# Block-sparse attention on one core: row maxima handed over by groups of heads, three work banks, scores in a ring of three banks by head

### What is the reference?

```python
q = heads(hidden_states @ Wq.T + bq)        # k, v alike; hidden_states = layernorm(x)
def attend(qx, kx, vx):
    scores = jnp.einsum('bhqd,bhkd->bhqk', qx, kx) * scale
    return jnp.einsum('bhqk,bhkd->bhqd', jax.nn.softmax(scores, axis=-1), vx)
first_ctx = attend(qb[:, :, 0], k, v)[:, :, None]
...
inner = jnp.einsum('bhlqd,bhlkd->bhlqk', mq, exp_k) * scale
first_band = jnp.einsum('bhlqd,bhkd->bhlqk', mq, kb[:, :, 0]) * scale
last_band = jnp.einsum('bhlqd,bhkd->bhlqk', mq, kb[:, :, -1]) * scale
aw = jax.nn.softmax(jnp.concatenate([first_band, inner, last_band], axis=-1), axis=-1)
...
x = x + _L0_attn_ref(_layernorm(x, axis=-1), ...)     # then cross-attention and experts
```

### What was edited?

The 72 slots of a unit go by groups of four heads, 36 for each. A unit now finds 24 of its own slots in its first 6 steps (4 a step) and 48 of the next unit's in the other 12, so the last unit has slots in its first 6 steps and the first stage does 48 alone. The maxima of each group are negated, turned and written by four DMAs separately: the second group at step 6 of its own unit, the first at step 15 of the unit before. The work banks are three, in turn; the scores have the other three of the six, one head each in a ring, and the exponential runs by head, four instructions at a step and not two. Two slots stand between the scores of the two pairs. In the last unit, from step 6 on, scores and exponentials go by two-bank pairs as before. A bank in the cross-attention's preparation moves too.

```diff
 SCALE = HEAD_DIM ** -0.5
 SHIFT = 64.0
 MAX_SLOTS = HH * STEPS
-R0_MAX, R1_MAX = MAX_SLOTS // 2, MAX_SLOTS // 2
-R0_FIRST, R0_ROUND = R0_MAX + 1, R0_MAX + 5
+GROUP_SLOTS = MAX_SLOTS // 2
+PER_STEP = MAX_SLOTS // UNIT_STEPS
+FIRST_SLOTS, TURN_FIRST = GROUP_SLOTS + 12, GROUP_SLOTS + 4
+OWN_STEPS = (MAX_SLOTS - FIRST_SLOTS) // PER_STEP
+WORK_BANKS, SCORE_BANKS = 3, 3
+R0_FIRST, R0_ROUND = FIRST_SLOTS // WORK_BANKS + 1, MAX_SLOTS // WORK_BANKS + 6
 R0_BEFORE = R0_FIRST - 2
-R1_ROUND = R1_MAX
+R1_FIRST, R1_ROUND = FIRST_SLOTS // WORK_BANKS, MAX_SLOTS // WORK_BANKS
...
-OUT_AT = UNIT_STEPS - 2
-PRIOR_OUT_AT = 2
-SHIFT_AT = UNIT_STEPS - 3
-
-PER_STEP = [4 if q - PRIOR_OUT_AT in (0, 1) else 5 for q in range(SHIFT_AT)]
-TAKEN_BY = [min(sum(PER_STEP[:q]), MAX_SLOTS) for q in range(UNIT_STEPS + 2)]
-assert TAKEN_BY[SHIFT_AT] == MAX_SLOTS
+PRIOR_OUT_AT, OUT_AT = 2, STEPS + 2
+SHIFT_AT = {0: UNIT_STEPS - 3, 1: OWN_STEPS}
 ALL_TILES = BATCH * TILES
...
 def max_part(i):
     pair, j = divmod(i, 2 * STEPS)
-    return (pair, j // 2, j % 2, j % 2) if j < 4 else (pair, j - 2, None, j % 2)
+    return (pair, j // 2, j % 2, i % WORK_BANKS) if j < 4 else (pair, j - 2, None, i % WORK_BANKS)
+
+
+def slots_of(q):
+    return range(FIRST_SLOTS + PER_STEP * q - (MAX_SLOTS if q >= OWN_STEPS else 0), FIRST_SLOTS + PER_STEP * (q + 1) - (MAX_SLOTS if q >= OWN_STEPS else 0))
 def work0_uses(ahead, what, j=0):
     def maxima(step):
-
...
@@ -105,9 +115,10 @@
         stats, stats3 = sb("stats", [P, HALF, 6]), sb("stats3", [P, HALF, 6])
         var_eps, var_eps3, halves_neg = (sb(name, [P, HALF]) for name in ("var_eps", "var_eps3", "halves_neg"))
         ps = ctx.enter_context(nc.psum_tensor("banks", [P, 8, 512], f32))
-        ST = [ps[:, 0:2, :], ps[:, 2:4, :]]
+        ST = [ps[:, i, :] for i in range(SCORE_BANKS)]
+        WIDE = [ps[:, 0:2, :], ps[:, 2:4, :]]
         PO = ps[:, 4:6, :]
-        WORK = [ps[:, 6, :], ps[:, 7, :]]
+        WORK = [ps[:, i, :] for i in (6, 7, 3)]
         mv2, rs2 = sb("mv2", [P, HALF, 2]), sb("rs2", [P, HALF])
...
@@ -376,15 +387,14 @@
                 rsqrt(b, 0)
                 rsqrt(b, 1)
-            def shift_rows(b, hf, first=None):
-
-                R = 2 * b + hf - 1
-                wait_apart(pool, work_used[0], R0_BEFORE + R0_ROUND * R + work0_uses(True, "shift") if first is None else R0_FIRST)
+            def shift_rows(b, hf, g, used):
+
+                wait_apart(pool, work_used[0], used)
                 for part in range(2):
                     for e in range(2):
                         row = 64 * e + ROWS + part
-                        pool.dma_start(Qst[hf][row:row + 1, e, :, :].rearrange("o j (s q) -> o (j s) q", q=BLOCK),
-                                       mT[hf][64 * part:64 * part + 64, 64 * e:64 * e + 64]).then_inc(m_in[hf], 16)
+                        pool.dma_start(Qst[hf][row:row + 1, e, 2 * g:2 * g + 2, :].rearrange("o j (s q) -> o (j s) q", q=BLOCK),
+                                       mT[hf][g][32 * part:32 * part + 32, 64 * e:64 * e + 64]).then_inc(m_in[hf][g], 16)
...
@@ -396,13 +406,14 @@
                 before = R0_BEFORE + R0_ROUND * (2 * b + hf)
                 if prior:
                     add_group(*prior, 1, [before + work0_uses(ahead, "prior_out1", j) for j in range(2)])
+                shift_rows(b, hf, 1, before + work0_uses(ahead, "shift1"))
+                add_group(b, hf, 0, [before + work0_uses(ahead, "out0", j) for j in range(2)])
                 if ahead:
-                    shift_rows(*ahead)
-                add_group(b, hf, 0, [before + work0_uses(ahead, "out0", j) for j in range(2)])
-                if not ahead:
+                    shift_rows(*ahead, 0, before + work0_uses(ahead, "shift0"))
+                else:
                     add_group(b, hf, 1, [before + work0_uses(ahead, "out1", j) for j in range(2)])
-            rounds(pool, lambda: shift_rows(0, 0, first=True), unit)
+            rounds(pool, lambda: shift_rows(0, 0, 0, -(-TURN_FIRST // WORK_BANKS) + 1), unit)
...
@@ -725,21 +736,24 @@
                 col = BLOCKS_OF_64 + of if piece else of
                 nc.vector.tensor_reduce(mx[:, pair, col:col + 1], WORK[r][:, 0:width], AX.X, ALU.max).then_inc(work_used[r], 1)
-            def shift(uses, b, hf):
-                n = 2 * b + hf
-
-                dve.wait_ge(work_used[0], uses.base[0] + uses.n[0])
-                dve.wait_ge(work_used[1], uses.base[1] + uses.n[1])
-                nc.vector.tensor_tensor(mx[:, :, 0:2], mx[:, :, 0:2], mx[:, :, BLOCKS_OF_64:BLOCKS_OF_64 + 2], ALU.max).then_inc(dve_step, 1)
+            def negate(uses, b, hf, g):
+                n = 2 * (2 * b + hf) + g
+                of = mx[:, 2 * g:2 * g + 2, :]
+
+                for r in range(WORK_BANKS):
+                    dve.wait_ge(work_used[r], uses.base[r] + uses.n[r])
+                nc.vector.tensor_tensor(of[:, :, 0:2], of[:, :, 0:2], of[:, :, BLOCKS_OF_64:BLOCKS_OF_64 + 2], ALU.max).then_inc(dve_step, 1)
                 dve.wait_ge(dve_step, 3 * n + 1)
-                hi, lo = (mm[:, 64 * k:64 * k + 64].rearrange("p (j s) -> p j s", s=BLOCKS_OF_64) for k in range(2))
-                nc.vector.tensor_scalar(hi, mx[:, :, 0:BLOCKS_OF_64], -1.0 / SHIFT, None, ALU.mult).then_inc(dve_step, 1)
+                hi, lo = (mm[:, g, 32 * k:32 * k + 32].rearrange("p (j s) -> p j s", s=BLOCKS_OF_64) for k in range(2))
+                nc.vector.tensor_scalar(hi, of[:, :, 0:BLOCKS_OF_64], -1.0 / SHIFT, None, ALU.mult).then_inc(dve_step, 1)
                 dve.wait_ge(dve_step, 3 * n + 2)
-                nc.vector.scalar_tensor_tensor(out=lo, in0=mx[:, :, 0:BLOCKS_OF_64], scalar=-1.0 / SHIFT, in1=hi,
+                nc.vector.scalar_tensor_tensor(out=lo, in0=of[:, :, 0:BLOCKS_OF_64], scalar=-1.0 / SHIFT, in1=hi,
                                                op0=ALU.mult, op1=ALU.subtract).then_inc(dve_step, 1)
+
+            def keep_shift(uses, b, hf, g):
                 dve.wait_ge(work_full[0], uses.next(0))
...
@@ -777,19 +796,25 @@
             def unit(b, hf, ahead, prior):
                 R = 2 * b + hf
-                uses = Uses([R0_BEFORE + R0_ROUND * R, R1_MAX + R1_ROUND * R])
+                uses = Uses([R0_BEFORE + R0_ROUND * R] + [R1_FIRST + R1_ROUND * R] * (WORK_BANKS - 1))
                 if not prior:
                     uses.n[0] = 2
-                for q in range(UNIT_STEPS + 1):
-                    if ahead:
-                        for i in range(TAKEN_BY[q], TAKEN_BY[q + 1]):
+                for q in range(UNIT_STEPS):
+                    if ahead or q < OWN_STEPS:
+                        for i in slots_of(q):
                             max_slot(uses, i)
+                    if q == OWN_STEPS - 1:
+                        negate(uses, b, hf, 1)
+                    if ahead and q == SHIFT_AT[0] - 1:
+                        negate(uses, *ahead, 0)
                     if q - PRIOR_OUT_AT in (0, 1) and prior:
                         normalise(uses, *prior, 1, [q - PRIOR_OUT_AT])
                     if q - OUT_AT in (0, 1):
                         normalise(uses, b, hf, 0, [q - OUT_AT])
-                    if q == SHIFT_AT and ahead:
-                        shift(uses, *ahead)
+                    if q == SHIFT_AT[1]:
+                        keep_shift(uses, b, hf, 1)
+                    if q == SHIFT_AT[0] and ahead:
+                        keep_shift(uses, *ahead, 0)
...
@@ -1028,8 +1053,13 @@
                         act.wait_ge(st_full[p], UNIT_STEPS * R + q + 1)
                         if p == 0:
                             act.wait_ge(pv_done[q % 3], UNIT_STEPS // 3 * R + q // 3)
-                        nc.scalar.activation(probs[q % 3][:, 2 * p:2 * p + 2, 0:width], ST[p][:, :, 0:width],
-                                             ACT.Exp, scale=SCALE).then_inc(exped[p], 1)
+                        if not ahead and q >= OWN_STEPS:
+                            nc.scalar.activation(probs[q % 3][:, 2 * p:2 * p + 2, 0:width], WIDE[p][:, :, 0:width],
+                                                 ACT.Exp, scale=SCALE).then_inc(exped, 2)
+                        else:
+                            for h in (2 * p, 2 * p + 1):
+                                nc.scalar.activation(probs[q % 3][:, h, 0:width], ST[(4 * q + h) % SCORE_BANKS][:, 0:width],
+                                                     ACT.Exp, scale=SCALE).then_inc(exped, 1)
...
@@ -1192,17 +1222,28 @@
                         last = nc.tensor.matmul(out_[:, P:P + band.stop - band.start], queries, K[:, band], start=True, stop=True)
                 last.then_inc(work_full[r], 1)
-            def shift(uses, b, hf):
-                pe.wait_ge(dve_step, 3 * (2 * b + hf) + 3)
-                pe.wait_ge(work_used[0], uses.next(0))
-                nc.tensor.transpose(WORK[0].bitcast(f16)[:, 0:P], mm[:], ident16[:]).then_inc(work_full[0], 1)
-
-            def scores(b, hf, q, p):
+            def shift(uses, b, hf, g):
```

(123 more changed lines are left out.)

1 line of the change is left out of this document (added).

### What did one profiled run look like?

The page is one execution under the profiler, slowest core; times in us unless marked ns, Lnnn a source line. Parts: engine busy times, 40 slices in busy tenths (PEclk is TensorE's granted clock), DMA queues, the critical chain, the costliest instruction groups (busy, mean ns, idle before and its releaser), DMA issues.

```text
span 1063.4 us, 31141 instructions
## 1 busy us (share of the span) xinstructions
PE 841.4 (79%) x11038; PEld 593.4 (56%) x11039; DVE 653.9 (61%) x1468; ACT 452.0 (43%) x787; POOL 323.5 (30%) x313
## 2 busy tenths in 40 slices
PE   2998676888887888788887676785299679999992
PEld 1564332555554454445555465674189558888881
DVE  5662576767675767667671267674856436666662
ACT  1331201554544354545557434443144235555551
POOL 5100000010101010100101226445277706677766
PEclk9999895999998999989999867765599979999997
DMA  5648600122131212131300299222243275566752
GB/s 159 202 149 198 218 2 2 28 56 50 42 69 42 45 41 68 38 72 33 76 3 4 79 300 255 79 99 70 96 166 118 104 251 93 99 107 115 116 93 25
DMA packets 106119, 102.68 MB, mean 97 GB/s; under 512 B 12403, under 2 KB 95552, under 8 KB 105872
## 3 DMA queue, kind: packets, MB, share of 16 engines
q1 hardware_dynamic: 90384, 83.65, 28.0%
q0 software_dynamic: 15616, 17.36, 9.1%
HBM read 46.93 MB, written 47.06 MB: 88 GB/s over the span
## 4 chain that ended last, share of the span: by engine, by line
PE 60%; DVE 16%; issue 8%; SPq 6%; DMA 4%; POOL 3%; ACT 2%; DVEq 0%; ACTq 0%; POOLq 0%
PE banks L1446 14%; PE banks L1238 9%; DVE mx L726 8%; PE banks L1459 7%; PE banks L1191 5%; PE banks L1161 4%; SPq L607 3%; PE banks L1192 3%; PE banks L1426 2%; PE banks L1187 2%; PE banks L1213 2%; SPq L551 2%; PE banks L1211 2%; DMA q_stack<-mT 2%; PE banks L1167 2%
## 5 line engine op out<-in xcount | busy, mean ns | idle before, releaser
L726 DVE TENSOR_REDUCE mx<-banks 128x1 f32<-128x320 f32 (+2 forms) x576 | 278.7, 524 | 102.4 <-PE banks L1192 56.9
L1031 ACT ACTIVATE probs<-banks 128x640 f32<-128x640 f32 (+1 forms) x288 | 207.3, 773 | 222.8 <-PE banks L1219 159.0
L1446 PE MATMUL banks<-xT,w_hi 128*128 128x256 f16 x896 | 160.8, 278 | 3.0 <-DVE xT L987 1.0
L1238 PE MATMUL banks<-probs,v 128*32 128x128 f32 (+2 forms) x3840 | 132.7, 274 | 3.9 <-issue 3.0
L1446 PE MATMUL banks<-xT,w_lo 128*128 128x256 f16 x448 | 124.4, 278 | 0.0
L386 POOL DMA_DIRECT2D q_stack<-mT x32 | 17.4, 550 | 344.7 <-DVE mT L742 344.5
L1191 PE MATMUL banks<-k_stack,q_stack 128*64 128x128 f16 x768 | 87.9, 242 | 31.8 <-DVE mx L726 28.6
L1238 PEld LDWEIGHTS banks<-probs,v 128*32 128x32 f32 x3840 | 90.9, 111 | 34.1 <-issue 9.8
L1446 PEld LDWEIGHTS banks<-xT,w_hi 128*128 (+1 forms) x896 | 89.2, 100 | 17.1 <-issue 4.7
L1101 ACT CAST xT<-banks 128x512 f16<-128x512 f32 x56 | 32.8, 586 | 135.7 <-PE banks L1426 135.7
L1191 PEld LDWEIGHTS banks<-k_stack,q_stack 128*64 128x64 f16 x768 | 42.0, 108 | 85.3 <-DVE mx L726 50.7
(11 more groups left out here) (185 smaller groups left out, 1510.4 us busy)
## 6 DMA issues: line engine op xcount, KB each, us to landing
slots<-blank SPq DMA_DIRECT2D x10, 1060.0 KB, 15.7
w_raw<-in_w_all SPq DMA_DIRECT2D x9, 768.0 KB, 5.7
k_stack<-qk_parts SPq DMA_DIRECT2D x96, 64.0 KB, 2.2
q_stack<-qk_parts SPq DMA_DIRECT2D x96, 64.0 KB, 2.2
blk_rows<-slots SPq DMA_DIRECT2D x20, 265.0 KB, 3.1
w_raw<-slots SPq DMA_DIRECT2D x20, 265.0 KB, 3.2
v_rows<-v_out SPq DMA_DIRECT2D x16, 272.0 KB, 4.0
v<-v_rows SPq DMA_DIRECT2D x8, 544.0 KB, 4.4
```

The source lines that it names most:

```text
L726: nc.vector.tensor_reduce(mx[:, pair, col:col + 1], WORK[r][:, 0:width], AX.X, ALU.max).then_inc(work_used[r], 1)
L1031: nc.scalar.activation(probs[q % 3][:, 2 * p:2 * p + 2, 0:width], ST[p][:, :, 0:width], ACT.Exp, scale=SCALE).then_inc(exped[p], 1)
L1238: last = nc.tensor.matmul(PO[32 * k:32 * k + 32, bank, at:at + tokens.stop - tokens.start], V[hf][:, which, key_tile, h * VW:h * VW + 32], ...
L1446: last = nc.tensor.matmul(ps[:, base + r, GROUP * m:GROUP * m + GROUP], w[:, e, which, c, P * m:P * m + P], (x_lo if lo else x_hi)[r][:, c ...
```

### How long did it take before?

| | |
|---|---|
| Time, median of 3 runs | 1067.39 us (1064.22 to 1068.4) |
| Profiled execution, its own time | 1065.11 us |
| Span of the profiled execution | 1063.4 us |
| Mean granted TensorE clock | 0.895 |
| TensorE busy (share of span) | 841.4 us (79%) |
| VectorE busy | 653.9 us (61%) |
| ScalarE busy | 452.0 us (43%) |
| GpSimd busy | 323.5 us (30%) |

### Faster or slower?

Run time went up by 1.8%.

The changed kernel takes 1084.38 us (1079.07 to 1091.59, 4 runs) where the kernel before takes 1065.81 us beside it: ratio 1.0177, 95% interval 1.01 to 1.0253. It is slower by 19 us. The profiled execution took 1079.07 us with a span of 1077.4 us, 14 us above the span of before, at a granted clock of 0.891 (before 0.895). The profile so holds 14 of the 19 us: it is of the fastest of the four executions, and the slower ones, up to 1091.59 us, had a lower clock over the whole program (down to 0.877). TensorE's busy share is 79% in both; the sum over all stages shows nothing of what happened.

The account below looks back on a forecast made before the run. The prediction took TensorE, with its waits for work banks and at unit starts, to bound the attention. From 1067 us it took 28 for the seven units and 12 for the ends, giving 1027 us, range 1006 to 1048.

Parts of the forecast that it names:

- Net I take 4 us off each of seven units: 28 us: Middle units: about 7 us of TensorE waits a unit go, 3 us of new waiting comes; 28 us less in all.
- the two terms of the sum: Middle units: about 7 us a unit of bank and unit-start waits, against 3 us a unit of new waiting for exponentials.
- TensorE bounds the attention and loses about 7 us a unit to slot banks and the unit's start: Middle units: TensorE busy 44.69 of 55 us; work-bank and unit-start waits cost it about 7 us a unit.
- the third bank: Slots in the middle units: with four slots in every step, it should remove most of the bank waits.
- The maxima of either group now land three steps before use, which removes the rest: Middle units: early maxima remove what bank changes leave of the waits, about 7 us a unit in all.
- The wait for the first head's exponential: Second pair's scores in each step: TensorE waits about 0.2 us a step, 3 us a unit.
- The ends: First stage 18 us less, last unit some 6 us more for its 24 slots; together 12 us gained.
- The strongest way to the other side: Ring of three scores: TensorE waits 0.6 us at each of 144 steps, 86 us; the kernel takes about 1092 us.
- cover for ScalarE: Between the pairs' scores: two slots (241.30 to 241.77 us) against one head's exponential, about 0.4 us; about 0.2 us waiting left.

### Why was the prediction wrong?

The main cause: the change takes a bank from the scores for the slots (a slot is the scores of one block of queries from which VectorE finds maxima), and puts two slots between the pairs' scores to cover the wait that this makes. The prediction had that as a gain, and it costs 28 us. The kernel with the handover by groups and the exponentials by head, but with two slot banks, four score banks and all slots behind both pairs' scores, took 1056.1 us; the changed kernel took 1084.4. Neither of the two is the loss by itself. With three banks for each and the pairs' scores side by side the kernel took 1161.7 us, since a ring of three score banks makes TensorE wait for an exponential that was only just issued. With the two slots between and banks four and two it took 1079.2 us, so once the slots stand there the choice of banks makes no clear difference. In a unit at full clock the two together put 3.4 us more ahead of the scores (0.8 to 4.2) and 1.9 us more ahead of the turn of the maxima (0.6 to 2.5), and the third slot bank saves 1.7 us ahead of slots (2.8 to 1.1). The handover by groups with the old banks and the old order took 1050.8 us, where the kernel before took 1068.9 us beside it. So the change holds a gain of 14 to 18 us and a loss of about 34.

Point by point:

- The step that failed is "Net I take 4 us off each of seven units: 28 us", 7 us of waits that go less 3 us of a new one; it came out as 27.8 us more. In a unit at full clock (53.6 to 56.2 us) 6.1 us of gaps went, and 4.2 us ahead of the scores came, which are the two terms of the sum. But 4.5 us came that it put at nothing: 2.5 ahead of the turn of the maxima, 0.9 more ahead of the turned outputs and 1.4 of busy time, less 0.3 elsewhere. That is 2.6 us more a unit, 18 us in seven.
- The other 10 us go with a lower clock over the seven units (0.93, before 0.96), which the sum had not either. They are busy time: TensorE was busy 20.2 us more (321.3 to 341.5), of which the 1.4 us a unit at full clock make 9.8. In its seven units the changed kernel's clock fell ten times to 1.2 GHz, and eight of these falls came within 2.3 us behind a wait ahead of the turn of the maxima; the kernel before fell twice. That these waits caused the falls is argued, not shown.
- That TensorE bounds the attention and loses about 7 us a unit to slot banks and the unit's start was right. In a unit at full clock before, 6.0 us of gaps lay ahead of slots and 1.2 at the start; in the changed kernel 1.1 and nearly none. But the third bank isn't what earns most of that: with the handover and four slots in every step alone, on two banks, the gaps ahead of slots are 3.2 us.
- "The maxima of either group now land three steps before use, which removes the rest" held for the DMA wait at a unit's start, but not for all of the rest. Over the starts of seven units TensorE stood 13.0 us before and 7.5 us after, of which 4.0 and 2.9 us are stops at two turns of the program's loop, where the profile shows nothing to wait for. And the turning itself now waits 1.26 us twice a unit (2.5 us; 0.6 with two banks). The turn needs the first work bank, and at steps 6 and 15 the fourth slot of the step, with three banks in turn, is in that same bank, behind all of VectorE's wide reductions. With two banks the fourth slot is always in the other one.
- The turned outputs, which use the same bank, wait 1.7 us a unit against 0.8 before; but with two banks and four slots a step they wait 1.5, so that comes with the slots' new places and not with the banks.
- The wait for the first head's exponential was forecast at 0.2 us a step, 3 us a unit; it is 4.2 us a unit. The size is nearly right, but not where it falls. A narrow step hides most of it behind the two slots. Of the 4.2 us, 2.5 are at the start of each group of heads, where the scores are 512 wide and ScalarE copies out the group before (1.02 us) between two exponentials; there TensorE waits up to 0.84 us.
- The ends nearly held: 18 us less was forecast for the first stage and 20 came; 6 more for the last unit, and 8 came, with 2 us less behind it.
- The strongest way to the other side had TensorE wait 0.6 us at each step on the ring of three, and 1092 us. The wait is there, but the closeness to 1084.4 us is luck: the ring's wait is 0.23 us a step with the slots between, and 0.7 us a step (1161.7 us) without them, and the rest of the loss came from terms that it had not either.
- The two slots between the pairs, which the prediction counted as cover for ScalarE only, are no free cover. On four score banks and two slot banks that place alone took 29 us (1050.8 to 1079.9 us), since it puts four slots in a row before VectorE and then none during scores and values: gaps ahead of slots 5.7 us a unit against 3.2. TensorE's busy time rose with it by 1.6 us a unit, the cause of which is not shown.
- The exponentials by head cost little: 3 to 5 us (1050.8 to 1056.1 us), in runs whose spreads overlap.

What stays open: how much of the handover's gain comes from the earlier handover, how much from the even spread of the slots. Its first stage is shorter (the first wide scores start at 162.5 us, before at 176.8) and its seven units took 375.0 us against 386.3, but the two parts were not run apart. Three score banks in another pattern, with the turn of the maxima on a bank of its own, weren't tried.

### What carries over to other kernels?

When a buffer moves from one ring to another, price both rings: what the one that gains stops waiting for, and the latency that the one that loses now exposes, from the end of the producer over the consumer's instruction and whatever else that consumer does in between (here a 1.02 us copy). A ring whose length isn't a multiple of what a step needs also shifts which bank a third user meets, so check each such user at its step. And first make the supply even: the handover by groups with four slots at every step, on the old two banks, took half of the gaps ahead of slots away (6.0 to 3.2 us a unit) without a bank.

### What did the runs show of the hardware?

Splitting the exponential is cheap when its parts follow each other. A pair of heads, 640 columns, took 0.70 us; one head of 320 took 0.43 us, and two heads in a row 0.77. The timeline of the kernel with two slots between and exponentials by pairs, and then that of the kernel with three and three banks and the slots behind both pairs:

```profile
259.46 0.70 ACT L1057 ACTIVATE probs<-banks 128x640 f32<-128x640 f32 x1 [0.74 <-PE banks L1257]
```

```profile
249.74 0.43 ACT L1061 ACTIVATE probs<-banks 128x320 f32<-128x320 f32 x1
...
250.37 0.77 ACT L1061 ACTIVATE probs<-banks 128x320 f32<-128x320 f32 x2 [0.20 <-PE banks L1260]
```

The two lengths give 0.27 us for 320 more columns, 0.84 ns a column, and 0.16 us for the instruction itself. The Trainium skill, page "ScalarE: Activation LUTs", section "Rules for kernel authors", budgets about 0.3 us for each activation whose bias is an operand of one value for each partition, and 0.83 ns an element. The slope agrees with this trace. The exponential here is given no such bias, and its fixed part is smaller, 0.16 us; by that budget a head would take 0.57 us as an estimate, and it took 0.43.

TensorE's clock was lower where short waits came at every step. A unit of the kernel with three and three banks and no slot between the pairs, with 0.7 us of waiting a step, has a granted clock of 0.85, so 30% of it at 1.2 GHz and the rest at 2.4; a unit of the changed kernel, whose waits are shorter and fewer, has 1.00. Over seven units the two have 0.84 and 0.93. The unit's busy time is longer at the lower clock, from 46.3 to 51.7 us for the same matmuls, so up to 5.4 of the 12.3 us between the two units (56.2 and 68.5) are slower matmuls and not waiting. The clock did not fall at just any of these waits. In the kernel with waits at every step it fell to 1.2 GHz 14 times in seven units, 13 of them within 2.7 us behind one of the 14 turns of the maxima, each of which waits 1.22 to 1.26 us; in the changed kernel, with turns that wait 1.26 to 1.41 us, it fell ten times, eight of them so. With the handover alone, where the turns wait under 0.3 us, it fell twice, 6.3 and 8.9 us behind a turn. But turns that wait 1.2 us are not enough by themselves: with the values between the pairs' scores there were four falls. The Trainium skill, page "TensorE: Matmul & The Clock Gate", section "A second HAM failure mode: psum-queue depth-cycling", tells of TensorE idling briefly and often between groups of matmuls as it goes through the PSUM banks, and of its clock going up and down with it. This trace agrees: the clock fell from 2.4 to 1.2 GHz and rose again in every unit, with 0.85 as the mean of one.

At two turns of the program's loop over the sequences TensorE stood still for up to 4.0 us with nothing in the profile to wait for. The waits of the kernel with the handover alone, 162.5 to 590 us (total, times, longest):

```profile
PE banks L1249 <- issue: 8.4, 4, 4.0
```

The same view of the kernel before, 176.8 to 600 us:

```profile
PE banks L1211 <- DMA q_stack<-mT: 13.5, 7, 4.8
...
PE banks L1211 <- issue: 4.3, 1, 4.3
```

There it stands once without a wait, for 4.3 us. At the other turn of the loop, at 339.2 us, it waits 3.0 us for the DMA of the maxima; the 4.8 us are the wait ahead of the first unit, where no loop turns. That the 3.0 us covered a second such stop, so that not all of the 13.5 us were to be had, is argued and not shown. The changed kernel stood 4.0 and 2.9 us at the same two places.
